# Running state of gated attention: one operation for both heads of a pair, masked by a block matrix

**Profile.** The page is one execution under the profiler, slowest core; times in us unless marked ns, Lnnn a source line. Parts: engine busy times, 40 slices in busy tenths (PEclk is TensorE's granted clock), DMA queues, the critical chain, the costliest instruction groups (busy, mean ns, idle before and its releaser), DMA issues.

```text
span 1602.4 us, 22168 instructions
## 1 busy us (share of the span) xinstructions
PE 1286.4 (80%) x6934; PEld 736.5 (46%) x6934; DVE 853.3 (53%) x2721; ACT 831.3 (52%) x1885; POOL 545.8 (34%) x511
## 2 busy tenths in 40 slices
PE   5999999999999978897718936788989896786460
PEld 2333443443443335454318834556656564454250
DVE  3544443364344254656452237787677876557425
ACT  4777677677767625554205524465465553353130
POOL 3555455445545502312555343211010111112253
PEclk9999999999999999998758968899999997997685
DMA  9000000000000000000057920000000000000172
GB/s 368 35 1 1 1 1 1 1 1 1 1 1 1 1 1 1 1 0 1 22 192 264 338 62 14 14 2 0 2 1 1 1 1 0 1 1 7 38 238 62
DMA packets 35074, 67.30 MB, mean 42 GB/s; under 512 B 5424, under 2 KB 21296, under 8 KB 33808
## 3 DMA queue, kind: packets, MB, share of 16 engines
q1 hardware_dynamic: 29328, 54.37, 9.8%
q0 software_dynamic: 5056, 10.36, 2.1%
q10 hardware_dynamic: 576, 1.16, 0.2%
HBM read 47.71 MB, written 18.15 MB: 41 GB/s over the span
## 4 chain that ended last, share of the span: by engine, by line
PE 59%; DVE 19%; issue 9%; ACT 6%; DMA 5%; POOL 2%; another core or an unknown queue 0%; DVEq 0%; ACTq 0%; POOLq 0%
PE bank L503 8%; PE bank L485 7%; PE bank L493 6%; PE bank L432 6%; DMA work<-xs,xi 4%; PE bank L608 3%; PE bank L475 3%; PE bank L565 3%; PE bank L579 3%; PE bank L806 2%; DVE work L1321 2%; PE bank L672 2%; PE bank L594 1%; PE bank L680 1%; POOL xs L1866 1%
## 5 line engine op out<-in xcount | busy, mean ns | idle before, releaser
L1813 POOL TENSOR_TENSOR work<-work 128x512 f32<-128x512 f32 x256 | 266.1, 1040 | 278.1 <-DVE work L1329 278.1
L944 ACT ACTIVATE work<-bank,work 128x512 f32<-128x512 f32 x256 | 176.5, 689 | 117.7 <-DVE work L1321 117.6
L1321 DVE TENSOR_REDUCE work<-bank 128x1 f32<-128x512 f32 x256 | 176.6, 690 | 76.7 <-PE bank L485 75.9
L493 PEld LDWEIGHTS bank<-cst,work 128*128 128x128 f32 x1024 | 110.5, 141 | 164.4 <-issue 106.0
L493 PE MATMUL bank<-cst,work 128*128 128x128 f32 x1024 | 160.0, 283 | 6.6 <-ACT work L952 6.0
L1329 DVE RECIPROCAL work<-work 128x1 f32<-128x1 f32 x256 | 41.9, 164 | 222.5 <-ACT work L944 222.2
L952 ACT ACTIVATE work<-bank 128x512 f32<-128x512 f32 x256 | 152.6, 597 | 0.5 <-PE bank L493 0.5
L485 PE MATMUL bank<-work 64*128 64x512 f32 x512 | 144.5, 641 | 3.4 <-ACT work L944 3.4
L1914 POOL TENSOR_TENSOR work<-work 128x512 f32<-128x512 f32 x32 | 40.8, 1274 | 302.5 <-PE bank L806 282.4
L1853 POOL TENSOR_TENSOR work<-work 128x1232 f32<-128x1232 f32 (+1 forms) x32 | 55.5, 1734 | 246.1 <-DVE work L1401 246.1
L503 PE MATMUL bank<-work 128*64 128x512 f32 x512 | 137.4, 617 | 0.7 <-ACT work L952 0.7
(11 more groups left out here) (232 smaller groups left out, 2495.3 us busy)
## 6 DMA issues: line engine op xcount, KB each, us to landing
W<-in_wC SPq DMA_DIRECT2D x39, 578.0 KB
xs<-gat SPq DMA_DIRECT2D x9, 1024.0 KB, 16.3
W<-in_wF SPq DMA_DIRECT2D x23, 321.0 KB
ys<-work SPq DMA_DIRECT2D x62, 64.0 KB
x_all<-in_x SPq DMA_DIRECT2D x4, 256.0 KB, 8.8
W<-in_L_attn_Wq SPq DMA_DIRECT2D x2, 512.0 KB, 5.5
W<-in_L_attn_Wv SPq DMA_DIRECT2D x2, 512.0 KB, 7.7
W<-in_L_attn_Wo SPq DMA_DIRECT2D x2, 512.0 KB, 8.9
```

The costliest lines, as they stand in the source:

```text
L493: m = nc.tensor.transpose(out[:, k * P:(k + 1) * P], pA[u % 5][:, k * P:(k + 1) * P], ident)
L944: A(pA[u % 5], bank[u % 3][:, :], ACT.Exp, bias=nmax[:, u % 8:u % 8 + 1], accum_out=rsum[0][:, u % 8:u % 8 + 1]).then_inc(sem("a_e"), 1)
L1321: V.tensor_reduce(nmax[:, u % 8:u % 8 + 1], bank[u % 3][:, :], AX, ALU.max, negate=True)\
L1813: G.tensor_tensor(pA[u % 5], pA[u % 5], rsum[1][:, u % 8:u % 8 + 1].to_broadcast([P, S]), ALU.mult)\
```

**Starting point.**

- time, median of 3 runs (lowest, highest): 1600.18 us (1599.1, 1600.49)
- profiled execution, its own time: 1604.25 us
- its span in the profile: 1602.4 us
- whole span: TensorE, VectorE, ScalarE, GpSimd busy: 80%, 53%, 52%, 34%
- stretch 983 to 1340 us: TensorE, VectorE, ScalarE, GpSimd busy: 299.96, 267.82, 189.72, 45.92 us of 357
- its granted TensorE clock: 0.96 of full speed

**Computes.**

```
q, k = silu(x @ Wq), silu(x @ Wk);  v = x @ Wv              # per head, 64 wide
log_alpha = -softplus(x @ Wa + ba)                          # one decay per token and head
cum  = cumsum(log_alpha)
attn = (q @ k.T) * exp(cum[i] - cum[j])   for j <= i, else 0
o    = attn @ v
o    = groupnorm(o) * gn_w + gn_b
out  = (o * sigmoid(x @ Wg)) @ Wo
```

**Patch.** Both heads of the pair are handled by one operation over 128 partitions. The scaling reads whole 128x128 tiles from PSUM and multiplies by 0.25 x 64 and by `block`, broadcast over the three chunks; so the blocks off the diagonal become 0 and the diagonal ones are scaled by 0.25. The two updates then run over whole tiles. The clearing of `stD` at the stage's start goes away.

```diff
@@ d_st(g), VectorE
                 st, el = v3(stD[g % 2], NT - 1), elD[g % 3]
-                halves = [slice(hh * DH, (hh + 1) * DH) for hh in range(2)]
-                for r in halves:
-                    i = V.tensor_scalar(st[r, :, r], v3(bank[4][:, 0:3 * P], NT - 1)[r, :, r], 0.25, None, ALU.mult)
-                link(i)
+                own = block.unsqueeze(1).to_broadcast([P, NT - 1, P])
+                link(V.scalar_tensor_tensor(out=st, in0=v3(bank[4][:, 0:3 * P], NT - 1), scalar=0.25 * DH, in1=own,
+                                            op0=ALU.mult, op1=ALU.mult))
                 for c in (1, 2):
-                    for r in halves:
-                        i = V.scalar_tensor_tensor(out=st[r, c, r], in0=st[r, c - 1, r], scalar=el[r, c * P + P - 1:c * P + P],
-                                                   in1=st[r, c, r], op0=ALU.mult, op1=ALU.add)
+                    i = V.scalar_tensor_tensor(out=st[:, c, :], in0=st[:, c - 1, :], scalar=el[:, c * P + P - 1:c * P + P],
+                                               in1=st[:, c, :], op0=ALU.mult, op1=ALU.add)
                     if c == 1:
                         link(i)
                 i.then_inc(sem("d_st"), 1)
@@ phase_d(), GpSimd
-                G.memset(lselD, 0.0)
-                for i in range(2):
-                    z = G.memset(stD[i], 0.0)
-                z.then_inc(sem("d_zero"), 1)
+                G.memset(lselD, 0.0).then_inc(sem("d_zero"), 1)
```

**Predicted.** TensorE bounds most of the gated attention stage, VectorE where norm work queues between groups. Saving 0.62 us in each of 10 groups on the chain gives 6.2 us; predicted 1594.2 us, range 1590.5 to 1598.5.

**Outcome.** The kernel needs nearly the same time, 0.45% less.

| | before | after |
|---|---|---|
| median of six runs (lowest, highest) | 1599.22 us (1598.41, 1600.49) | 1591.92 us (1588.02, 1596.93) |
| ratio, 95% interval | | 0.9955 (0.9935 to 0.9975) |
| profiled execution, its own time | 1604.25 us | 1596.93 us |
| its span in the profile | 1602.4 us | 1595.1 us |
| stage, from TensorE's first transpose (L451) to the last group's statistics | 394.52 us | 386.75 us |

The kernel got faster by 7.3 us, 0.45%. The whole change, timed once more on another chip beside the kernel before, took 1593.87 against 1598.83 us, ratio 0.9965 (0.9953 to 0.9977). The two traces of this table differ in the stage by 7.77 us, and after it by nothing. That last agreement is chance: in the ten traces of this document the time after the stage ranges from 255.4 to 259.3 us and the time ahead of it from 945.3 to 950.3, though no edit touches either.

What follows compares the result with a forecast made beforehand.

Steps and rivals of the forecast that it cites:

- Two wide operations are cheaper than four narrow ones: State operations on VectorE: more elements a partition cost less than the fixed part of four removed instructions.
- 1.36 us for the new form, so 0.62 us less: VectorE, each group: scaling about 0.57 us, two updates of 350 ns, three gaps of some 0.03 us; was 1.98 us.
- On the chain in 10 of 32 groups: Gated attention stage: both changed lines lie on the chain of waits in 10 of the 32 groups.
- There the saving passes on in full: In the 10 groups on the chain, the whole 0.62 us reaches TensorE's projection: 6.2 us.
- another wait was uncovered: Groups on the chain: where saving 0.62 us uncovers another wait, the gain is less.
- Off the chain it gives nothing: Most of VectorE's 20 us saving over 32 groups is off the path, where VectorE idles for TensorE.
- The two GpSimd clears give nothing: Stage start: the removed clears ended before VectorE's first operation could start, so removing them gains nothing.
- The way to the other side: Scaling at half rate, about 1.0 us, and longer-waiting updates: 10 groups gain nothing, some lose 0.3 us; 1603 us; slower 0.03.

Runs made afterwards that it cites:

- four partial kernels: Against the kernel before: new form in 11 chain groups alone 1595.89 us, in the 21 others 1599.57, updates alone 1600.4, scaling alone 1599.45; all keep the stD clears.

**Why the prediction was right, and where its terms were off.**

**The main cause.** The kernel got faster because the state operations of a group take 1.24 us on VectorE instead of 1.98, 0.74 us less, and because in 11 of 32 groups VectorE's queue is what TensorE waits for. (These operations take each group's running state out of PSUM, scale it and add the decayed state of the chunk before.) In the trace of the change these 11 steps between groups are together 6.34 us shorter (a step reaches from one group's scaling to the next one's) than in a second trace of the kernel before, of 7.32 us by which the stage is shorter. With the new form in those 11 groups alone the kernel took 1595.89 us, with it in the 21 others alone 1599.57, against 1599.1 before. By trace nearly all of the gain is in the 11; by time what can be seen of it is, 3.2 us against nothing in the 21. The rest of the 7.3 us, or of the 5.0 us of a second comparison, neither part brought alone.

**Direction, size and range.** Forecast were 1594.2 us, 6.0 us below the 1600.18 us known then, and 1590.5 to 1598.5; measured 1591.92 us, 7.3 us below the 1599.22 us of six runs, and in a second comparison 1593.87 against 1598.83 us, 5.0 us below. The gain forecast lies between the two. The mechanism was right: time on the chain counts, time off it does not. That its sum, 10 groups x 0.62 = 6.2 us (which would give 1594.0 us), comes so near the 6.3 us of the 11 steps in the trace is luck, as its terms were off both ways:

- *Two wide operations are cheaper than four narrow ones.* Right: 352 ns for 128 columns against 281 for 64, and one scaling of 551 ns against two of 353. The Trainium skill (VectorE: DVE Perf Modes, section "The TRN2 errata — SBUF-src ops pay a fixed extra latency per instruction") says that an operation that reads SBUF pays a fixed extra cost for each instruction, so a large tile pays it once and many small ones each pay it. This trace agrees: 64 more columns cost an update 71 ns, and some 210 ns of it remain. The prediction speaks of four removed instructions; six became three.
- *1.36 us for the new form, so 0.62 us less.* It took 1.24 us, 0.74 less. The scaling was 551 ns where 0.57 us was assumed, and two updates of 350 ns with their gaps were put too high: the operation behind a pair starts 0.66 us after the pair began, before the end that the profile gives the second.
- *On the chain in 10 of 32 groups.* A miscount; the chain of waits passes through the old operations in 11 groups, in both traces of the kernel before.
- *There the saving passes on in full.* This step failed in part. Full 0.7 us came in groups 0, 15, 16, 23 and 24; 0.50, 0.48 and 0.51 us came in 13, 21 and 29, 0.27 to 0.33 in 8 and 30, and 0.56 in the last. Full passage would have given 11 x 0.74 = 8.1 us, and 6.3 came. After the change the chain passes through the state operations in seven groups only: 0, 8, 15, 16, 23, 24 and 31, the last. In 13, 21, 29 and 30 another wait was uncovered, as the prediction said could happen. In group 13 the chain after comes from ScalarE's gate tanh (L1163) and goes straight through TensorE:

```profile
1129.10 0.61 ACT work L1163
1129.70 0.14 issue
1129.84 0.47 PE bank L763
1130.31 0.23 PE bank L764
1130.54 0.23 PE bank L765
1130.76 0.34 PE bank L744 x2
1131.10 0.16 issue
1131.26 0.38 PE bank L754
1131.64 1.09 PE bank L774 x16
```

In step 8 no other wait took the missing 0.4 us, but TensorE's clock, which is low in most of this step in every trace. The step in the second trace of the kernel before and in the trace of the change (length, then PE, PEld, DVE, ACT, POOL busy, then the clock):

```profile
1074.97:1086.41 11.44, 7.05 (x42) 5.70 (x42) 8.61 (x21) 1.58 (x3) 1.27 (x1) 0.70 0.01 2
```

```profile
1076.55:1087.66 11.11, 7.47 (x42) 6.11 (x42) 7.94 (x17) 1.58 (x3) 1.27 (x1) 0.69 0.01 1
```

The same 42 matmuls take 0.42 us more, and with it the 0.33 us that came make up the saving. In the first trace of the kernel before they took 7.47 us too, and against that trace the step is 0.74 us shorter.

- *Off the chain it gives nothing.* Nearly: the steps after groups 7, 11, 19 and 27 got 0.11 to 0.13 us shorter, half a microsecond in all. It is in the traces, but too little for the medians.
- *The two GpSimd clears give nothing.* Right by the medians (1592.82 us with the clears put back, 1593.87 without), wrong in its reason. In the one trace that was read they had ended in time; in a second trace of the same kernel VectorE's first operation waited for them and came 2.54 instead of 1.94 us after TensorE's transpose. So up to 0.6 us depended on when GpSimd came out of its gathers.
- *The way to the other side*, a scaling at half the rate with about 1.0 us, did not occur: it took 551 ns.

**What the prediction did not have: TensorE's clock.** Some 1.6 us are at stake in each of two steps, those that begin with the scalings of groups 16 and 24; shortly before each TensorE waits 1.5 us for ScalarE. With the updates alone widened the clock fell in both steps in both traces, the 44 matmuls of the step took 7.4 instead of 5.8 us, and the kernel took 1600.4 us where 1593.7 was expected. With the scaling alone it fell in one, and the kernel took 1599.45 us. Two traces of the whole change differ in this: step 16 took 8.85 us in one and 10.46 in the other. The Trainium skill (TensorE: Matmul & The Clock Gate, section "Part 1: The HAM clock gate (the "warmup" mystery)") says that a gate sets the clock to the half or the full rate by how busy TensorE has been, and that the point of the change varies between runs of one kernel. The traces of the whole change agree; with the updates alone two traces agreed with each other.

What stays open: why the clock falls with one form and not with another, since the wait of 1.5 us is the same with and without a fall and the one that follows it is even longer in the kernel before (0.98 us, no fall) than with the updates alone (0.54 us, a fall), and how often it falls in the executions that were only timed. With its two falls the stage of the updates alone is still 1.6 us shorter in the trace, but the kernel took 1.3 us longer, in an interval from 1 us faster to 2 us slower. All four partial kernels lag behind their stage so, by 1.2 to 2.9 us, the whole change with and without the clears by 0 to 2.0. The falls in steps 16 and 24 are therefore a part of what the partial kernels lack, and the rest is open. Why the two comparisons of the whole change gave 7.3 and 5.0 us is open too: one fall more or less is 1.6 us, the time outside the stage differs by up to 5 us ahead of it and 4 us behind it between traces, and single timed executions of the kernel before ranged from 1594.67 to 1602.52 us.

**What to carry to other kernels.**

Two half-height operations on the same columns are worth merging even when the merged one computes twice as many columns, some of them thrown away, as long as an operation is short and its fixed part dominates; a constant mask folded into an operation that reads PSUM anyway keeps the blocks apart at little cost. Count the groups where the operation stands on the chain, multiply by the saving, and look at each kind of them for the next wait below: here three quarters of the bound of 8.1 us arrived in the trace. And take a second trace of the kernel before: two traces of it differ in five of 33 lengths by 0.4 to 0.8 us by chance, as much as the effect in one group.

**What the runs showed of the hardware.**

- TensorE's clock fell to the lower level for some 3 us, at a cost of 1.4 to 1.6 us each, though TensorE had only waited for 1.5 us and then for 0.25 to 0.8 us before. In two traces of the kernel before it did not fall there after waits of 1.5 us and then 1.0 us. Whether it does can differ between two executions of one program, and can repeat between two of another.
- A partial change can measure as nothing though most of its steps on the chain are shorter: the updates alone saved 0.45 us in five of them, lost 1.1 us in each of two steps to such falls, and measured 1.0003 (0.9994 to 1.0013).
- Between two executions of one program the lower level can also last longer: over the two steps from the scaling of group 3 to that of group 5 the mean granted clock was 0.78 in one trace of the kernel before and 0.82 in the other, and the stretch took 30.37 and 29.02 us.
- An update of 64x64 takes 281 ns and one of 128x128 352 ns. The scaling from PSUM with a broadcast second operand of 128x384 took 551 ns beside 683 for 128x512 without broadcast: 132 ns for 128 columns more, near the 71 ns for 64 of the updates, so the broadcast cost nothing that shows.
